# Adding the last expert rows into the output by accumulating scatters

**Profile.** How to read it: one execution, slowest core, us unless ns; L and a number is a source line. 1 busy time by engine, 2 the same in 40 slices (tenths; PEclk the granted TensorE clock), 3 DMA queues, 4 the chain that set the end, 5 groups by cost and what they waited for, 6 DMA issues and landing times. The chain is left out here.

```text
span 1703.1 us, 36518 instructions
## 1 busy us (share of the span) xinstructions
PE 1235.1 (73%) x13953; PEld 659.7 (39%) x13953; DVE 1175.8 (69%) x2641; ACT 945.3 (56%) x1507; POOL 570.0 (33%) x1034
## 2 busy tenths in 40 slices
PE   2664564447767788999997373877778999998756
PEld 2653454346542222223233273654222222233346
DVE  4348598625778989997873255476898999886234
ACT  1225775112345678878887241134566788888612
POOL 2431177045764321221112434375341111112333
PEclk9976665568579999999999596756999999999958
DMA  8410000022002100000000182000000000000022
GB/s 254 100 49 1 1 4 3 13 69 60 1 1 72 36 2 1 2 1 3 2 2 1 40 213 62 3 0 1 1 1 2 1 2 1 2 2 2 8 56 79
DMA packets 59134, 49.03 MB, mean 29 GB/s; under 512 B 7105, under 2 KB 54194, under 8 KB 58610
## 3 DMA queue, kind: packets, MB, share of 16 engines
q1 hardware_dynamic: 53282, 35.84, 7.9%
q0 software_dynamic: 4736, 9.74, 1.7%
q10 hardware_dynamic: 944, 1.10, 0.2%
HBM read 32.72 MB, written 18.38 MB: 30 GB/s over the span
## 5 line engine op out<-in xcount | busy, mean ns | idle before, releaser
L1808 DVE TENSOR_REDUCE arena<-psum 128x1 f32<-128x512 f32 (+4 forms) x1152 | 680.8, 656 | 138.7 <-PE psum L1619 97.6
L1751 ACT ACTIVATE arena<-psum 128x1024 f32<-128x1024 f32 (+3 forms) x640 | 558.1, 900 | 179.8 <-PE psum L1641 170.7
L1657 PE MATMUL psum<-arena 128*9 128x256 f32 (+2 forms) x4352 | 338.3, 387 | 0.9 <-POOL arena L1868 0.8
L1619 PE MATMUL psum<-arena 64*128 64x128 bf16 (+3 forms) x1664 | 223.1, 316 | 94.7 <-DVE arena L1808 87.0
L1641 PE MATMUL psum<-arena 64*128 64x512 bf16 (+3 forms) x1280 | 227.7, 356 | 23.3 <-ACT arena L1751 16.1
L1868 POOL TENSOR_SCALAR_AFFINE_SELECT arena<-arena 128x256 f32<-128x256 f32 x256 | 103.4, 408 | 367.9 <-ACT arena L1751 364.8
L1619 PEld LDWEIGHTS psum<-arena 64*128 64x128 bf16 x1664 | 69.2, 95 | 270.9 <-DVE arena L1808 233.2
L1641 PEld LDWEIGHTS psum<-arena 64*128 64x128 bf16 x1280 | 62.9, 94 | 175.9 <-ACT arena L1751 78.6
L1657 PEld LDWEIGHTS psum<-arena 128*9 128x9 f32 x4352 | 67.5, 88 | 151.8 <-issue 117.5
L1846 POOL CAST arena<-arena 128x16 bf16<-128x16 f32 x64 | 16.4, 257 | 283.9 <-DVE arena L1813 281.8
L688 DVE TENSOR_SCALAR small<-psum,YT 128x128 f32<-128x128 f32 x168 | 50.6, 343 | 77.7 <-PE psum L598 76.8
(11 more groups left out here) (357 smaller groups left out, 2011.5 us busy)
## 6 DMA issues: line engine op xcount, KB each, us to landing
arena<-taps SPq DMA_DIRECT2D x8, 1024.0 KB
big_w<-in_w SPq DMA_DIRECT2D x2, 2048.0 KB, 19.3
ACCn<-made_rows SPq DMA_DIRECT2D x16, 256.0 KB, 3.8
regions<-sorted_rows SPq DMA_DIRECT2D x5, 741.8 KB, 4.6
sorted_rows<-arena SPq DMA_DIRECT2D x2, 1483.5 KB, 13.9
ACCn<-regions SPq DMA_DIRECT2D x32, 64.5 KB, 1.8
w<-in_w SPq DMA_DIRECT2D x2, 1024.0 KB
ACCn<-sorted_rows SPq DMA_DIRECT2D x6, 258.0 KB, 3.0
```

The lines of the kernel that those rows point to most:

```text
L1619: mm = pe.matmul(psum[:, bank_of(("max", (v, m + r))), at:at + w], plain_q[v % 2][rows, a, i * P:(i + 1) * P], keys[rows, 2 * hq + a, key: ...
L1657: mm = pe.matmul(psum[32 * hh:32 * hh + 9, O_BANK, lo:hi], values[:, tile_of(v, j), 4 * hq + hh, :], prob[(t + hh // 2) % N_PROB][:, hh % ...
L1751: act.activation(prob[t % N_PROB][:, :, off:GW], both, ACT.Exp, scale=INV_SQRT_HD).then_inc(a_got, 1)
L1808: dve.tensor_reduce(place, rows, AX.X, ALU.max).then_inc(a_max_got, 1)
```

**Old kernel.**

- median of 3 runs: 1702.85 us (1698.28 to 1703.96)
- the profiled execution's own time: 1704.4 us
- its span: 1703.1 us
- granted TensorE clock, mean: 0.847
- busy: PE, VectorE, ScalarE, GpSimd: 1235.1, 1175.8, 945.3, 570.0 us
- last expert loop, first weight product to last bias add: 1646.6 to 1691.2 us

**Reference program.**

```python
def _L1_ffn_ref(x, ...):
    def moe(x, gate_w, gate_b, W1, b1, W2, b2):
        logits = x @ gate_w.T + gate_b
        top = jnp.argmax(logits, axis=-1)
        onehot = jax.nn.one_hot(top, N_EXPERTS, dtype=x.dtype)
        h = jax.nn.relu(jnp.einsum('btd,ehd->bteh', x, W1) + b1)
        y = jnp.einsum('bteh,edh->bted', h, W2) + b2
        return jnp.einsum('bted,bte->btd', y, onehot)
    x = x + mla_attention(rmsnorm(x, norm1_w), ...)
    x = x + moe(rmsnorm(x, norm2_w), gate_w, gate_b, W1, b1, W2, b2)
    return x
...
x = x + 0.5 * _L1_ffn_ref(_layernorm(x, axis=-1), ...)   # the last line of reference()
```

**Modification.** In the last call (c = 3, `far` false) the rows X + 0.5 Y are made ahead of the expert loop and stored to the output at once. The second bias is halved in place, the bias add becomes psum times 0.5 plus the halved bias, and each scatter of a made tile goes to the output itself with an add, dropping indices past row 2,047. The load back, the last addition and the final stores go away. The calls before keep their code. In the far call the `x_with_attention` instructions stay beside tiles 3 to 6.

```diff
@@ moe_pool
                 pool.wait_ge(row_made, TILES_BEFORE[c] + s + 1)
-                pool.indirect_dma_start(made_rows, bass.IndirectOffsetOnAxis(to, 0),
-                                        made[q % 2][:, s % GT, :], None).then_inc(rows_made[q % 2], 16)
+                if c == 3:
+                    pool.indirect_dma_start(out[0], bass.IndirectOffsetOnAxis(to, 0), made[q % 2][:, s % GT, :], None, bounds_check=T - 1,
+                                            oob_is_err=False, compute_op=ALU.add).then_inc(rows_made[q % 2], 16)
+                else:
+                    pool.indirect_dma_start(made_rows, bass.IndirectOffsetOnAxis(to, 0),
+                                            made[q % 2][:, s % GT, :], None).then_inc(rows_made[q % 2], 16)
@@ moe_dve, add_bias
-                dve.tensor_tensor(made[q % 2][:, r % GT, :], psum[:, 4 + r % 2, 0:D], b2[:, bass.ds(expert[r] * D, D)],
-                                  ALU.add).then_inc(row_made, 1)
+                row, bias = made[q % 2][:, r % GT, :], b2[:, bass.ds(expert[r] * D, D)]
+                if c == 3:
+                    dve.scalar_tensor_tensor(out=row, in0=psum[:, 4 + r % 2, 0:D], scalar=0.5, in1=bias, op0=ALU.mult,
+                                             op1=ALU.add).then_inc(row_made, 1)
+                else:
+                    dve.tensor_tensor(row, psum[:, 4 + r % 2, 0:D], bias, ALU.add).then_inc(row_made, 1)
@@ moe_dve, ahead of its loop
             dve.wait_ge(bias_in, bias_count)
+            if c == 3:
+                chain(dve.tensor_scalar(b2, b2, 0.5, None, ALU.mult))
@@ latent_block
+        x_done, stored = sem("x_done"), sem("stored")
+
+        def x_with_attention(g):
+            return dve.scalar_tensor_tensor(out=X[:, rows_of(g), :], in0=Y[:, rows_of(g), :], scalar=0.5, in1=X[:, rows_of(g), :],
+                                            op0=ALU.mult, op1=ALU.add)
...
             tables_dve(c)
+            if not far:
+
+                for g in range(NG):
+                    x_with_attention(g).then_inc(x_done, 1)
+                    sp.wait_ge(x_done, g + 1)
+                    sp.dma_start(out_view[:, rows_of(g), :], X[:, rows_of(g), :]).then_inc(stored, 16)
+                pool.wait_ge(stored, 16 * NG)
             moe_sp(c)
             moe_pool(c)
             moe_pe(c, w2_1)
 
             def beside_dve(s):
-                if 0 <= s - 3 < NG:
-                    g = s - 3
-                    dve.scalar_tensor_tensor(out=X[:, rows_of(g), :], in0=Y[:, rows_of(g), :], scalar=0.5, in1=X[:, rows_of(g), :],
-                                             op0=ALU.mult, op1=ALU.add).then_inc(dve_step.sem, dve_step.up())
+                if far and 0 <= s - 3 < NG:
+                    x_with_attention(s - 3).then_inc(dve_step.sem, dve_step.up())
                     dve.wait_ge(dve_step.sem, dve_step.n)
...
-            made_back_sp(c)
+            if far:
+                made_back_sp(c)
+            else:
+                for k in range(2):
+                    sp.wait_ge(rows_made[k], rows_done(c, CHUNKS[c] - 1, k))
             leave_moe(c)
@@ the end of build
-        x_done, stored = sem("x_done"), sem("stored")
-        for g in range(NG):
-            dve.wait_ge(made_in[g], 16 * 4)
-            dve.scalar_tensor_tensor(out=X[:, rows_of(g), :], in0=ACC[:, rows_of(g), :], scalar=0.5, in1=X[:, rows_of(g), :],
-                                     op0=ALU.mult, op1=ALU.add).then_inc(x_done, 1)
-            sp.wait_ge(x_done, g + 1)
-            sp.dma_start(out_view[:, rows_of(g), :], X[:, rows_of(g), :]).then_inc(stored, 16)
         sp.wait_ge(stored, 16 * NG)
```

**Outcome.** Run time stayed within half a per cent, down by 0.23%.

The changed kernel takes 1700.22 us (median of 20 runs, 1696.11 to 1704.68), the kernel before in the same comparison 1702.74 us (median of 20, 1698.20 to 1709.77). The ratio is 0.9977, with a 95% interval of 0.9967 to 0.9988: about 4 us faster by the ratio, inside a band of 2 to 6 us. The forecast was 9 us, to 1694.0 us.

What follows compares the result with a forecast made beforehand. The prediction took DMA latency to bound the end and VectorE to pace the loop at tiles 3 to 6. It summed 1702.85 - 9.4 - 2.7 + 1.5 + 1.7 to about 1694.0 us, range 1689.0 to 1699.0 us.

Steps and rivals of the forecast that it cites:

- All that lies behind the last scatter's landing goes away, 9.4 us: At the kernel's end: loads back, last addition and last store, everything behind the landing at 1693.68, vanish, saving 9.4 us.
- The four additions leave the loop, 2.7 us: Beside tiles 3 to 6, where VectorE paces the loop: removing four additions of 0.7 us each saves about 2.7 us.
- The last scatter takes 4 us to land for 2.25, 1.7 us more, and the earlier ones are hidden: At the end: read, add and write delay the last landing 1.7 us; earlier scatters hide behind tile time and spare buffer.
- The stores and the bias load delay the loop by 1.5 us, and the additions moved there are free, as VectorE idled 13 us: Ahead of the loop: stores beside the sorted-row scatters delay it 1.5 us; moved additions cost nothing during VectorE's 13.12 us wait.
- The rival in which adding scatters would queue up in the DMA engines: In the loop: adding scatters of some 4 us free buffers late, stretching it 20 to 30 us; slower overall given 0.05.

**Why the prediction missed.**

**Main cause of the measured outcome.** The load back, the last addition and the final stores did go, and that is nearly the whole win: from the last scatter's start to the end of the span the kernel takes 2.81 us for 11.67, 8.86 us less. With the four additions out of it the loop should have been at least 2.5 us shorter, and it is only 0.56 us shorter. And 5.2 us are given back outside it: the last scatter starts 2.67 us later behind the last bias add, and the loop starts 2.52 us later. What mainly keeps the win at 4 us, where 9 were forecast, is the bounds check of the scatters. GpSimd loads its bound into a register behind the wait for each bias add, and this costs 3.1 us from the logit addition to the end in the trace (73.13 us, and 69.99 with the bound set once, ahead of the loop): each scatter starts 0.78 us behind its bias add for 0.28, VectorE's next weight copy then begins 0.6 us into the scatter and takes 0.68 us for 0.43, and VectorE is on the loop's path. The add lengthens each scatter from 0.98 to 1.56 us; with the add alone taken off, the last scatter started 1.52 us behind the last bias add for 3.23. And the first load of the loop is issued 2.43 us later, 1.44 us of it due to the early stores.

The steps of the forecast, term by term, by the traces:

- *All that lies behind the last scatter's landing goes away, 9.4 us.* It did. The landing itself is no slower with the add: 1.25 us from the scatter's end for 1.29.
- *The four additions leave the loop, 2.7 us.* The mechanism was right, and the size near: where the bound was set once, or was absent, the loop was 40.87 or 40.86 us for 44.25, 3.4 us shorter; 2.5 us of it lie between the first and the last weight copy (33.22 us for 35.70), where the additions were. The other 0.9 us lie behind the last copy, where the last two bias adds of the kernel before came late for a reason that stays open; 0.67 us of it went as well when the kernel before, with its additions in place, got a bounds check and nothing else, so it is not to be counted with the additions. In the changed kernel 2.8 us of the 3.4 are taken back, and 0.56 us are left. The step that failed is the unspoken one that a bounds check on a scatter is free: it was put at nothing. The forecast priced the scatter by "must read, add and write", the side of the DMA engines alone. The kernel before had a trace of what was coming: two weight copies of 0.57 us for 0.43 stand in its loop, each 0.62 us into a scatter that started 0.75 us behind its bias add, in the tiles with a second wait.
- *The last scatter takes 4 us to land for 2.25, 1.7 us more, and the earlier ones are hidden.* The cost sat elsewhere. It is GpSimd's own time to issue, 1.56 us plus 0.30 us of gap, against tiles that come every 1 to 1.5 us at the end. The last scatter's start to the end of the span takes 2.81 us for a landing of 2.25, and the last scatter starts 2.67 us later behind the last bias add: 3.2 us for 1.7.
- *The stores and the bias load delay the loop by 1.5 us, and the additions moved there are free, as VectorE idled 13 us.* The delay measured 2.5 us. With the early stores left out the first load came 1.44 us sooner, mostly because the scatters of the sorted rows, for which it waits, landed sooner (2.51 us from the end of the last one to the load, for 4.22). The remaining 1.0 us is a difference of traces and not isolated. Part of it fits the additions: a scatter of sorted rows beside them takes 1.36 us for 0.96, and they hold back the bias load.

So the sum was -9.4 - 2.7 + 1.5 + 1.7 = -8.9 us, and the trace has -8.86 (last scatter to the end, with the 0.56 us of longer issue) - 0.56 + 2.67 + 2.52 = -4.23 us. Of the 4.7 us between the two, 2.1 us lie in the loop, 1.5 us at the last scatters and 1.0 us ahead of the loop. The rival in which adding scatters would queue up in the DMA engines and stretch the loop by 20 to 30 us did not show: dropping nearly all their rows left the loop at 43.67 us for 43.69.

On the copy and the scatter, the Trainium skill (SBUF — State Buffer, "Who interferes with whom") says that a VectorE copy in a two-port mode and GpSimd share one pair of ports, and that whoever issues first holds it for its whole instruction while the other fully blocks. This case's traces agree that the two collide, and differ on the extent: a copy that starts at 1661.83, 0.58 us into a scatter of 1.56 us that began at 1661.25, ends at 1662.54, before the scatter's end at 1662.81; and one that starts 1.08 us into a scatter of 1.60 us takes its plain 0.43 us. The measurement decides: here only a part of the scatter holds the copy up. Since the spans on GpSimd are rough in this profile, where that part begins and ends is known only from the copies: starts 0.52 to 0.63 us in are held up, starts 0.79 us in and later hardly or not at all. Four copies that start 0.48 to 0.51 us in, beside the first scatter of a loop, take 0.43 us too. That it is the ports was not isolated; that it is GpSimd's work on the scatter and not the data it moves was.

Open: how much the bound set once wins in timed runs (ratio 0.9972 with it, 0.9977 without, intervals overlapping); why a register move of 29 ns, or a second wait, starts a scatter 0.5 us later; and how the 1.0 us ahead of the loop divides between the scatters and the bias load.

**What to carry to other kernels.**

Count an indirect DMA by GpSimd's time as well as by its landing: an add made it 1.56 us for 0.98, and where items come faster than GpSimd can issue, the difference piles up right at the end. Put what a waiting instruction needs into registers ahead of the wait: with the bound of the bounds check set once, the loop took 40.87 us for 43.69. And a delay of half a microsecond on an engine with slack can still cost, if it moves that engine's work on top of an instruction of the engine that paces the loop; so look at where in the neighbour's instruction a slow one starts, not only at busy shares.

**What the hardware showed that was not expected.**

A scatter with the add cuts its rows into more packets, though the bytes are the same: 2736 packets for 1.25 MB in 19 scatters (144 each), where plain ones need 608 (32 each), with or without a bounds check. Rows dropped by the bound save neither: with 0.03 MB left of 1.05 there were still 2736 packets, and GpSimd's time stayed at 1.56 us. The read, add and write itself did not show in the landing: 1.25 us from the scatter's end to the end of the span, and 1.17 us with nearly all rows dropped. And the weight copy's duration depends on when it starts within the scatter: 0.43 to 0.45 us from 0.79 us on, 0.64 to 0.78 us at 0.52 to 0.63 us beside a scatter with a bounds check or an add, 0.57 us at 0.62 us beside a plain one. Wherever a held copy starts, it ends at nearly the same moment of the scatter: 1.28 to 1.29 us in with the add (1.31 to 1.34 us beside the first two scatters of a loop, which are a little longer), 1.23 to 1.25 us with the bounds check alone, 1.19 us with neither. Less its plain 0.43 us, it looks as if the copy waits until about 0.85, 0.81 and 0.76 us into the scatter; that is an estimate from these ends. So a copy that comes 0.3 us later is not held up at all.
